# A fused attention and expert kernel: the output step and a mask half move on VectorE, matmuls and GpSimd drains are added

**Trace summary.** How to read it: one execution, slowest core, us unless ns; L and a number is a source line. 1 busy time by engine, 2 the same in 40 slices (tenths; PEclk the granted TensorE clock), 3 DMA queues, 4 the chain that set the end, 5 groups by cost and what they waited for, 6 DMA issues and landing times. The chain is left out here.

```text
span 831.1 us, 24525 instructions
## 1 busy us (share of the span) xinstructions
PE 784.5 (94%) x8886; PEld 688.8 (83%) x8886; DVE 671.8 (81%) x1488; ACT 657.0 (79%) x1047; POOL 305.9 (37%) x674
## 2 busy tenths in 40 slices
PE   5799999999999999999999999995899999999992
PEld 4568888888888888888888888874899999999992
DVE  6888888888888888888888888885888788888870
ACT  5489999899889988988998899993466676778750
POOL 6311224244254252342442533323404343354343
PEclk9899999999999999999999999998999999999997
DMA  9931202022021020220220201016635575758621
GB/s 290 257 95 28 46 2 59 21 40 59 2 59 41 20 60 22 39 59 13 49 51 9 59 28 34 27 27 224 215 116 143 154 225 150 231 151 247 193 27 22
DMA packets 54645, 74.76 MB, mean 90 GB/s; under 512 B 4732, under 2 KB 47356, under 8 KB 54524
## 3 DMA queue, kind: packets, MB, share of 16 engines
q1 hardware_dynamic: 45372, 56.34, 21.6%
q0 software_dynamic: 9152, 16.85, 12.1%
HBM read 65.68 MB, written 16.37 MB: 99 GB/s over the span
## 5 line engine op out<-in xcount | busy, mean ns | idle before, releaser
L908 PE MATMUL ps<-ident,scores 128*128 128x128 f32 x2048 | 275.6, 278 | 2.9 <-DVE probsT L821 1.4
L908 PEld LDWEIGHTS ps<-ident,scores 128*128 128x128 f32 x2048 | 227.0, 141 | 53.6 <-ACT probsT L499 20.4
L499 ACT COPY probsT<-ps 128x512 f32<-128x512 f32 x384 | 212.4, 588 | 59.5 <-PE ps L908 59.5
L473 ACT ACTIVATE scores<-scores,row_min 128x2048 f32<-128x2048 f32 x127 | 256.2, 2017 | 1.6 <-DVE row_min L706 1.6
L706 DVE CUSTOM_DVE_ANT_0 scores<-ps,mask,row_min 128x1024 f32<-128x1024 f32 x128 | 164.3, 1284 | 31.2 <-DVE row_min L684 20.8
L684 DVE CUSTOM_DVE_ANT_0 scores<-ps,mask 128x1024 f32<-128x1024 f32 x128 | 156.5, 1223 | 35.9 <-PE ps L891 32.9
L891 PE MATMUL ps<-keysT,queriesT 96*128 96x512 f32 x512 | 156.1, 422 | 5.6 <-issue 2.4
L927 PE MATMUL ps<-probsT,values 128*32 128x128 f32 x4096 | 137.9, 276 | 0.8 <-DVE outT L828 0.8
L927 PEld LDWEIGHTS ps<-probsT,values 128*32 128x32 f32 x4096 | 104.2, 109 | 21.8 <-issue 21.8
L1347 POOL DMA_INDIRECT out<-y_sb,ids x43 | 76.2, 1772 | 117.2 <-ACT y_sb L1407 104.4
L891 PEld LDWEIGHTS ps<-keysT,queriesT 96*128 96x128 f32 x512 | 86.1, 191 | 23.6 <-DVE row_min L706 8.6
(11 more groups left out here) (227 smaller groups left out, 1070.3 us busy)
## 6 DMA issues: line engine op xcount, KB each, us to landing
w_raw<-in_L_ffn_W SPq DMA_DIRECT2D x32, 1024.0 KB, 7.1
mask<-in_adj POOLq DMA_DIRECT2D x16, 512.0 KB, 6.3
slots_x<-probsT SPq DMA_DIRECT2D x16, 260.0 KB, 7.8
x_in_sb<-slots_x SPq DMA_DIRECT2D x16, 260.0 KB, 2.9
scores<-in_L_gnn_x SPq DMA_DIRECT2D x4, 512.0 KB, 7.7
x_q<-in_x SPq DMA_DIRECT2D x16, 128.0 KB, 2.2
probsT<-in_x SPq DMA_DIRECT2D x1, 2048.0 KB, 14.6
values<-in_L_gnn_v SPq DMA_DIRECT2D x1, 2048.0 KB, 18.5
```

The costliest lines, as they stand in the source:

```text
L473: nc.scalar.activation(buf, buf, ACT.Exp, bias=row_min[:, 1, g % 4:g % 4 + 1], scale=-1.0, accum_out=row_sum[:, bass.ds(t * H + g, 1)]).th ...
L499: nc.scalar.copy(probsT[:, g, BPG * grp:BPG * grp + BPG, :], t_ps[grp % 2][:, :].rearrange("p (c n) -> p c n", n=P)).then_inc(act_ev, 1)
L908: last = nc.tensor.transpose(t_ps[grp % 2][:, i * P:i * P + P], scores[:, h % SM, m:m + P], ident[:, :])
```

**Timings so far.**

| | before |
|---|---|
| time, median of 3 | 833.5 us (832.8 to 835.46) |
| profiled execution | 832.86 us, its span 831.1 us |
| TensorE matmul busy | 784.5 us (94%) |
| VectorE busy | 671.8 us (81%) |
| ScalarE busy | 657.0 us (79%) |
| GpSimd busy | 305.9 us (37%) |
| TensorE busy from 100 to 570 us (attention) | 467.05 of 470 us, granted clock 1.00 |
| granted clock, 20 to 31 us and 31 to 45 us | 0.84 and 0.76 |

**Task.**

```python
def attention(x1, x2, v, adj):            # x1 = layernorm(x)
    q = x1.reshape(n, 8, -1).transpose(1, 0, 2) * 32 ** -0.5
    k = x2.reshape(n, 8, -1).transpose(1, 0, 2)
    vv = v.reshape(n, 8, -1).transpose(1, 0, 2)
    scores = einsum('hnd,hmd->hnm', q, k)
    scores = where(adj > 0, scores, -9e15)
    out = einsum('hnm,hmd->hnd', softmax(scores), vv)
    return out.transpose(1, 0, 2).reshape(n, -1)

x = x + attention(layernorm(x), x2, v, adj)
xf = layernorm(x)
w, idx = top_k(xf @ Wg + bg, 2)           # combine: softmax(w) put at idx, 0 elsewhere
for e in range(16):
    y = gelu(xf @ W1[e] + b1[e]) @ W2[e] + b2[e]
    out = out + combine[:, e:e+1] * y
return x + out
```

**Modification.** The output step of the tile before stays in the eighth head, but moves from between the two halves of the row minimum to behind the second half and behind VectorE's copy of transposed probabilities. The second half of the next tile's mask is made in head index 4, where it was made in head index 6 (counted from 0); the first half stays at 3. TensorE gets ten products of the identity with itself, written to a PSUM bank whose content nobody reads, ahead of the first key tile, and twelve ahead of the ninth. In the expert stage GpSimd executes a drain after it has read the row numbers and weights of blocks 2, 8 and 14.

```diff
@@ vector, tile @@
-                if phase != FIRST and h == 7:
-                    dve.wait_ge(exp_done, H * it)
-                    wait(dve, att_ready, it - 1)
-                    nc.vector.reciprocal(r_den[:, :], row_sum[:, bass.ds((it - 1) * H, H)]).then_inc(den_ready, 1)
-                    dve.wait_ge(den_ready, it)
-                    dve.wait_ge(o_tr, it)
-                    wait(dve, x1_ready, it - 1)
-                    nc.vector.tensor_tensor(att[:, :].rearrange("p (h d) -> p h d", d=DH),
-                                            a_ps[:, 0:D].rearrange("p (h d) -> p h d", d=DH),
-                                            r_den[:, :].unsqueeze(2).to_broadcast([P, H, DH]), ALU.mult).then_inc(att_ready, 1)
-                    if to_route(it) is not None:
-                        copy_ranks(to_route(it))
                 route_step_at(it, h, 0)
                 if phase != DRAIN:
                     dve.wait_ge(s_done, 2 * u + 2)
...
                     copy_group(t, g, 2)
+                if phase != FIRST and h == 7:
...
+                        copy_ranks(to_route(it))
                 route_step_at(it, h, 1)
-                if phase in (FIRST, MID) and h in (3, 6):
-                    mask_half(it + 1, h // 6, 1 - odd)
+                if phase in (FIRST, MID) and h in (3, 4):
+                    mask_half(it + 1, h - 3, 1 - odd)
@@ tensor @@
         pe.wait_ge(ident_ready, 1)
 
+        def keep_warm(rounds):
+            for _ in range(rounds):
+                nc.tensor.matmul(a_ps[:, 0:P], ident[:, :], ident[:, :], start=True, stop=True)
+
+        keep_warm(10)
         for q in range(4):
+            if q == 2:
+                keep_warm(12)
             for t in keys_of(q):
@@ expert stage, gpsimd @@
             read_meta(s, s % 2, loads_to(s))
+            if s in (2, 8, 14):
+                nc.gpsimd.drain()
```

More of the change, by code:

```diff
@@ L724, in tile @@
                     copy_group(t, g, 2)
+                if phase != FIRST and h == 7:
+                    dve.wait_ge(exp_done, H * it)
+                    wait(dve, att_ready, it - 1)
+                    nc.vector.reciprocal(r_den[:, :], row_sum[:, bass.ds((it - 1) * H, H)]).then_inc(den_ready, 1)
+                    dve.wait_ge(den_ready, it)
+                    dve.wait_ge(o_tr, it)
+                    wait(dve, x1_ready, it - 1)
+                    nc.vector.tensor_tensor(att[:, :].rearrange("p (h d) -> p h d", d=DH),
+                                            a_ps[:, 0:D].rearrange("p (h d) -> p h d", d=DH),
+                                            r_den[:, :].unsqueeze(2).to_broadcast([P, H, DH]), ALU.mult).then_inc(att_ready, 1)
+                    if to_route(it) is not None:
+                        copy_ranks(to_route(it))
                 route_step_at(it, h, 1)
-                if phase in (FIRST, MID) and h in (3, 6):
-                    mask_half(it + 1, h // 6, 1 - odd)
+                if phase in (FIRST, MID) and h in (3, 4):
+                    mask_half(it + 1, h - 3, 1 - odd)
                 if phase != FIRST and h in (1, 5):
```

**Forecast.** TensorE was taken to set the pace in attention, stopping once per tile for VectorE. The sum was 833.5 - 5.5 (attention) - 1.3 (key stage) + 1 (last tile) - 0.7 (drains) = 827.0 us, range 823.0 to 831.5.

**After the run.** Faster: a run takes 1.2% less time than it did.

The changed kernel takes 823.24 us (median of four runs, 822.75 to 824.38), the kernel before 833.18 us in the same comparison (832.8 to 835.46). The ratio is 0.9877 with a 95% interval of 0.9856 to 0.9898: 9.9 us faster, where 6.5 were forecast. The profiled execution took 822.81 us.

A forecast was written before the change was run, and what follows sets the result against it.

The forecast's parts named there:

- Attention: Score half behind the eighth head: TensorE's 0.43 us wait for the row minimum goes in fifteen tiles, 5 to 6 us gained.
- The last tile: In the last tile the output step ends just before VectorE waits for GpSimd's residual rows: about 1 us lost.
- The drains: Behind the last scatter's issue the span runs on 8.5 us; earlier GpSimd drains might shorten that, 0.7 us in the sum.
- The key stage: First key tiles and tiles 8 to 11: products in idle time keep TensorE's clock up, 1 to 1.5 us gained.
- The rival, 837 us: First head of each tile: late output step makes VectorE wait for GpSimd, 837 us; chance of a slower kernel 0.04.

**Why the prediction was wrong in size: attention came out as forecast, the drains were sized far too small.**

The forecast was 827.0 us, in a range of 823.0 to 831.5, and 833.5 us before; measured were 823.24 us, 0.24 us inside the lower end of the range, and 833.18 us before (ratio 0.9877, 0.9856 to 0.9898). The main cause of the measured gain is the three GpSimd drains, which took some 6 us off the end of the program: put alone into the kernel before they gave 828.14 us against 834.17. The second is the output step moved behind the row minimum, which took a wait of 0.43 us per tile off TensorE: alone it gave 830.18 us against 833.99. What is left, the mask half and the added products, brought nothing that was measured: the changed kernel without its drains took 0.9952 of the time (0.9938 to 0.9967), the output step alone 0.9955 (0.9939 to 0.9970).

- **Attention, forecast 5 to 6 us: right.** The forecast said that the weights of the score half behind the eighth head wait about 0.43 us per tile for a row minimum with the output step between its halves, and that VectorE has the slack to do the step later. From the first to the last score the kernel before took 523.5 us, the changed one 518.3, and the move alone 518.5. With the mask half moved alone it took 522.2 us; beside the move it adds nothing that was measured.
- **The last tile, forecast 1 us lost: right.** The forecast said that the output step, now late, would make VectorE wait for GpSimd's residual rows behind the last tile. VectorE now waits 0.81 us for them there, and 1.1 us of the gain is gone between the last score and the first expert product.
- **The drains, forecast "about a us", 0.7 in the sum: this is the step that failed.** The forecast saw that the span goes on for 8.5 us behind the last scatter's issue, said that drains might shorten this, and did not ask what fills it. The DMAs were done after 2 us, and then came 6.4 us in which no engine and no DMA was busy. With the drains 1.2 us of it are left, and the last scatter is issued 0.5 us sooner: 5.8 us, eight times the term. One drain behind block 14 was enough (end of 3.28 us), one behind block 2, with 40 of 75 indirect DMAs still to come, gave about half (6.05 us), and the changed kernel without drains had the long end again (8.54 us, 830.35 us). So something is left to do that grows with GpSimd's indirect DMAs since its last drain, 0.07 to 0.08 us for each, and the end of the program pays for it unless a drain in the expert stage did so where GpSimd waits anyway. That the forecast called the drains off the path of the experts was right; but the end of the span depends on what GpSimd did before it.
- **The key stage, forecast 1 to 1.5 us gained: too high; 0.12 us here.** The forecast said that products in TensorE's idle time keep its clock up, so that the slow key tiles take the time of the fast ones. The granted clock in tiles 8 to 11 was 1.00 of full speed where it had been 0.59 to 0.77, and their products took 3.8 us for 5.46. What was mis-sized first is the price of the added products: they were taken to fit into idle time, but they ran into the tiles, and the first tile started 1.05 us late, the ninth 0.78 us late. What was mis-sized second is what the clock is worth here, since TensorE is not all that sets this stage. The six kernels without such products reached the first score at 30.82 to 31.07 us, whether the clock in tiles 8 to 11 stayed at 1.00 (two of them) or fell (four). With the products it came at 30.95 us in the changed kernel and at 29.97 in the changed kernel without drains, whose start has the same instructions. So the term came to 0.1 us in one execution and to 1.1 in another; a kernel with fewer products was not tried, nor the products alone.
- **The rival, 837 us, did not come about.** It said that VectorE would wait for GpSimd's rows in the first head of every tile. Only the last tile shows that wait. In the others the first half of the row minimum stands between, 1.23 us, and the rows are there when it ends: none of the fourteen reads of them in the tiles before (L596) waits.

The sum of the forecast was 5.5 + 1.3 - 1 + 0.7 = 6.5 us; the traces have 5.3 + 0.1 - 1.1 + 5.8 = 10.1 us. Two terms were right, one was 1.2 us too high, and one was 5.1 us too low.

The Trainium skill, page "VectorE: DVE Perf Modes", section "The DRAIN you can't avoid", gives a constant 12 ns or so for the drains of the preamble and postamble, on all five engines. The drains of this change stand inside the kernel, and that figure does not hold for them: behind the single drain after block 14 GpSimd issued nothing for 8.14 us. The page "DMA: Bandwidth & Descriptors" of the Trainium skill, section "SWDGE vs HWDGE vs iDMA", says that for DMAs issued from GpSimd a program on GpSimd's own cores computes the descriptors and writes them into rings in SBUF. A remainder on GpSimd for each such DMA would go with that, but no run here shows what the drain does or waits for; this stays open. That the remainder grows in step with the number rests on three numbers of DMAs (75, 40 and 6 since the last drain), and the number was not varied apart from the rows that the DMAs move.

**What to carry to other kernels.**

An empty stretch at the end of a span is a cost like any other: look at what ran last and on which engine, and if it is GpSimd with many indirect DMAs behind it, try a drain where GpSimd waits anyway. When an engine makes the bottleneck wait between two parts of one result, move what stands between them behind the result, and check the first and the last turn of the loop on their own, since there the slack is different. Products that are to hold the clock have to be done before the work that they are for is ready to start, and they pay only where TensorE sets the pace.

**What was not expected of the hardware.**

- The remainder of the indirect DMAs: 8.5, 6.05 and 3.28 us of end with 75, 40 and 6 indirect DMAs since the last drain, with all engines and DMA queues idle from 2 us behind the last issue. No row of the profile names it; it shows only as time in which nothing runs.
- The last block's first scatter was issued 1.02 us after its rows without a drain (four kernels) and 0.49 to 0.50 us after them with a drain anywhere in the expert stage, even 190 us before (four kernels).
- The start is not the same from execution to execution: the ten first products of the same code took 4.43 us (3.08 to 7.51) in one and 3.89 us (3.08 to 6.97) in another, at a granted clock that reads 1.00 in both. Without products tiles 8 to 11 ran at a granted clock of 1.00 in two executions and fell to between 0.50 and 0.59 at their start in four.
